# Feed-forward joined to attention and experts in one program block, q, k, v weights split in its last unit, and SSD operands on multiples of 128 bytes

## The edit

In SSD the rows of the B, C and dt weights and of the tile bcd grow from 272 to 288 elements, of which 272 are still used, and five tiles of TensorE operands are allocated ahead of the small ones; with this every operand starts on a multiple of 128 bytes. The feed-forward becomes a set of functions, one for each engine, that run inside the program block of attention and experts, with fixed SBUF places and attention's PSUM banks. In its last unit, from the second token block on, ScalarE and GpSimd split the q, k and v weights, a quarter of one of them behind each hidden tile. The first chunk's transposes are issued ahead of the last down product, and the normalizations of the last two token blocks come behind the last additions and behind attention's first chunk. At the start of the experts, one more group of expert products goes into attention's tail, the router's third part is issued within chunk 14, and its fourth part is cut in two around low_out of chunk 15.

```diff
@@ -359,15 +359,16 @@
     with ExitStack() as ctx:
         k = Kit(nc, ctx, "ssd")
         BC = NH + 2 * NS
+        ROW = BC + NH
         half = NH // 2
         wx_hi, wx_lo = (k.sb(n, [P, IT, DI], F32R) for n in ("wx_hi", "wx_lo"))
-        wb_hi, wb_lo = (k.sb(n, [P, IT, BC], F32R) for n in ("wb_hi", "wb_lo"))
+        wb_hi, wb_lo = (k.sb(n, [P, IT, ROW], F32R) for n in ("wb_hi", "wb_lo"))
         wo_hi, wo_lo = (k.sb(n, [P, IT, DM], F32R) for n in ("wo_hi", "wo_lo"))
         x1 = k.sb("x1", [P, 2, IT, P], F32R)
         xin = (x0, x1)
         z_raw = k.sb("z_raw", [P, IT, P])
         res = k.sb("res", [P, DM])
-        bcd = k.sb("bcd", [P, BC])
+        bcd = k.sb("bcd", [P, ROW])
         bct = k.sb("bct", [P, 2 * NS])
         xf = k.sb("xf", [P, NH, HD])
         xdec = k.sb("xdec", [P, NH, HD])
@@ -376,6 +377,11 @@
         rr = k.sb("rr", [P, DM])
         cb_m = k.sb("cb_m", [P, P])
         tri, strict, ones = (k.sb(n, [P, P]) for n in ("tri", "strict", "ones"))
+        c_hi = k.sb("c_hi", [P, P], F32R)
+        c_two = k.sb("c_two", [P, P], F32R)
+        d_cur = k.sb("d_cur", [P, P])
+        d_lhs = k.sb("d_lhs", [P, P], F32R)
+        d_rhs = k.sb("d_rhs", [P, 4, P], F32R)
         keep = k.sb("keep", [P, NCH])
         dtw = wdt[:, DI:DI + NH]
         dtb, a_pos, d_skip = (per_head[:, i] for i in range(3))
@@ -388,11 +394,6 @@
         row_mask = k.sb("row_mask", [P, 4])
         row_head = k.sb("row_head", [P, 4])
         SIGN, ODD, MINUS, PLUS = (row_mask[:, i:i + 1] for i in range(4))
-        c_hi = k.sb("c_hi", [P, P], F32R)
-        c_two = k.sb("c_two", [P, P], F32R)
-        d_cur = k.sb("d_cur", [P, P])
-        d_lhs = k.sb("d_lhs", [P, P], F32R)
-        d_rhs = k.sb("d_rhs", [P, 4, P], F32R)
         ed = k.sb("ed", [P, 3, NH])
         ek = k.sb("ek", [P, NH])
         stats, mv = k.sb("stats", [P, 6]), k.sb("mv", [P, 2])
...
@@ -1498,7 +988,363 @@
+def ffn_part(nc, t, ident, acc, k, pos, pu, pd, w_qkv, wq_hi, wq_lo, s_whi, s_wlo):
+
+
+    UNITS, NE, F = 4, 16, 4
+    LAST_M = F * NB * UNITS
+    m_ = Map(nc, "ffn", pos)
+    xc_hi, xc_lo = (m_.sb(n, [P, NB, KT, SEQ], F32R) for n in ("xc_hi", "xc_lo"))
+    dn_raw = m_.sb("dn_raw", [P, F, DM])
+    up_raw = m_.sb("up_raw", [P, F, KT, P])
+    up_hi, up_lo = (m_.sb(n, [P, F, KT, P], F32R) for n in ("up_hi", "up_lo"))
+    dn_hi, dn_lo = (m_.sb(n, [P, F, DM], F32R) for n in ("dn_hi", "dn_lo"))
+    h_hi, h_lo = (m_.sb(n, [P, F, SEQ], F32R) for n in ("h_hi", "h_lo"))
+    h_f = m_.sb("h_f", [P, 2, SEQ])
+    cmp1, cmp2 = (m_.sb(n, [P, CPB, NE, NE]) for n in ("cmp1", "cmp2"))
+    wts = m_.sb("wts", [P, NCH, NE])
+    rw_raw = m_.sb("rw_raw", [P, KT, NE])
+    rw = m_.sb("rw", [P, KT, 2 * NE], F32R)
+    rb = m_.sb("rb", [P, NE])
+    lower = m_.sb("lower", [P, NE, NE])
+    lg, pr, sel = (m_.sb(n, [P, CPB, NE]) for n in ("lg", "pr", "sel"))
...
+    def gpsimd(pool, ahead):
...
+        def unit(u, first, last):
+            for tt in range(NB):
+                for f in range(F):
+                    m = F * NB * u + F * tt + f
+                    pool.wait_ge(s_hhi, m + 1)
+                    nc.gpsimd.tensor_tensor(h_lo[:, f], h_f[:, f % 2], raw(h_hi[:, f]), ALU.subtract).then_inc(s_hlo, 1)
+                    if last and tt:
+                        pool.wait_ge(s_whi, F * (tt - 1) + f + 1)
+                        nc.gpsimd.tensor_tensor(wq_lo[tt - 1][:, f], w_qkv[:, f, bass.ts(tt - 1, DM)],
+                                                raw(wq_hi[tt - 1][:, f]), ALU.subtract).then_inc(s_wlo, 1)
+                    if last and tt >= 2 and f == 1:
+                        deviations(tt - 1)
+
+        def deviations(n):
+            pool.wait_ge(s_mv, CPB * n)
+            inverse_deviations(nc, pool, mv[:], rstd[:], minus_half[:], s_eps, s_rstd, n)
+
+        units(pool, unit)
+        deviations(NB - 1)
+        ahead()
+        deviations(NB)
+
+    def scalar(act):
...
+                    if last and tt:
+                        act.wait_ge(s_wq, 16)
+                        act.wait_ge(s_up, F * NB * u + F * tt)
+                        nc.scalar.activation(wq_hi[tt - 1][:, f], w_qkv[:, f, bass.ts(tt - 1, DM)],
+                                             ACT.Copy).then_inc(s_whi, 1)
...
+        units(pe, unit)
+        for f in range(F):
+            if f == F - 1:
+                pe.wait_ge(s_hf, LAST_M - F + 1)
+                ahead()
+            down(LAST_M - F + f, f, NB - 1, UNITS - 1, False)
...
+        units(dve, unit)
+        for f in range(F):
+            if f == F - 1:
+                ahead()
+            add_down(LAST_M - F + f, f, NB - 1, UNITS - 1)
+        for part in range(F):
+            finish(NB - 2, part)
+        return lambda: [finish(NB - 1, part) for part in range(F)]
...
-def attn_experts(nc, t, ident, acc, w_qkv):
+def ffn_attn_experts(nc, t, ident, acc, w_qkv):
...
-        FIRST = ((0, 0), (0, 1), (1, 0))
+        FIRST = ((0, 0), (0, 1), (1, 0), (2, 0))
...
+        at_a = Map(nc, "attn", pos)
+        wq_hi = [at_a.sb(f"wq_hi{i}", [P, KT, DM], F32R) for i in range(3)]
+        qT = at_a.sb("qT", [P, CPB, G, P])
+        wq_lo = [at_a.sb(f"wq_lo{i}", [P, KT, DM], F32R) for i in range(3)]
+        aq, kk = at_a.sb("q", [P, DM]), at_a.sb("k", [P, DM])
+        o_hi, o_lo = (at_a.sb(n, [P, KT, P], F32R) for n in ("o_hi", "o_lo"))
         wp_raw = at_a.sb("wp_raw", [P, KT, DM])
...
+        ffn = ffn_part(nc, t, ident, acc, k, pos, [b[:] for b in (pt, pq, pk, pv)],
+                       [pvk[:, 0], pvk[:, 1], po[:, 0], po[:, 1]], w_qkv, wq_hi, wq_lo, s_whi, s_wlo)
+        f_end = ffn.ends
...
@@ -1698,8 +1557,12 @@
 
         @block.sync
         def _(sp):
+            ffn.sync(sp)
+            sp.wait_ge(f_end["s_ulo"], f_end["weights"])
             sp.dma_start(bias[:], t["proj_b"]).then_inc(s_bias, 16)
+            sp.wait_ge(f_end["s_dlo"], f_end["weights"])
             sp.dma_start(wp_raw[:], t["proj_w"]).then_inc(s_w, 16)
+            sp.wait_ge(f_end["s_norm"], NCH)
             sp.dma_start(rw_raw[:], t["e_router"]).then_inc(s_small, 16)
             sp.dma_start(rb[:], t["e_rb"]).then_inc(s_small, 16)
 
...
@@ -1920,6 +1788,8 @@
                 if n:
                     act.wait_ge(s_qT, n)
                 nc.scalar.activation(aq[:], pq[:], ACT.Relu).then_inc(s_qr, 1)
+                if n == TOKENS_AT + 1:
+                    router_functions(0, 1)
                 turns = AHEAD.get(n, ())
                 if turns:
                     ahead_x(turns[0])
@@ -1939,13 +1809,11 @@
...
@@ -2034,8 +1902,9 @@
                 if not at(n, 0):
                     hidden_high(n - 1, (1, 1), used_by(n - 1, 7))
                     hidden_high(n - 1, (0, 1), used_by(n - 1, 7))
-                take(n, 0, 0, s_e1, 0, 1)
-                take(n, 1, 0, s_e1, 0, 1)
+                if not at(n, 0):
+                    take(n, 0, 0, s_e1, 0, 1)
+                    take(n, 1, 0, s_e1, 0, 1)
                 if at(n, SLOTS):
                     x_high(1, 5)
                     x_high(1, 6)
@@ -2080,10 +1949,8 @@
                 if at(n, SLOTS - 1):
                     x_high(1, 3)
 
-            for i, (kt, w) in enumerate(W_CUTS):
-                if i == 2:
-                    cut_x(0)
-                nc.scalar.activation(wq_hi[:, kt, w], w_qkv[:, kt, w], ACT.Copy).then_inc(s_whi, 1)
+            ffn.scalar(act)
+            cut_x(0)
             for n in range(NCH):
                 chunk(n)
                 if n == 8:
@@ -2108,6 +1975,8 @@
             cut_out(TAIL + 2)
             norm_out(TAIL)
             x_high(0, 3)
+            take(0, 0, 0, s_e1, 0, 1)
+            take(0, 1, 0, s_e1, 0, 1)
             cut_out(TAIL + 3)
             norm_out(TAIL + 1)
             x_high(0, 5)
@@ -2125,6 +1994,7 @@
             def turn_x(n):
                 if n:
                     pe.wait_ge(s_xlo, n)
+                pe.wait_ge(f_end["s_norm"], n + 1)
                 for kt in range(KT):
                     ins = pe.transpose(pt[:, bass.ts(kt, P)], acc[:, n, bass.ts(kt, P)], ident[:])
                 ins.then_inc(s_xT, 1)
@@ -2142,10 +2012,10 @@
             def qkv(i, sem, cut_first):
 
                 if cut_first:
-                    pe.wait_ge(s_wlo, i + 2)
+                    pe.wait_ge(s_wlo, KT * (i + 1))
                 for kt in range(KT):
                     ins = product(pe, (pq, pk, pv)[i][:], (ax_hi[:, kt], ax_lo[:, kt]),
-                                  (wq_hi[:, kt, bass.ts(i, DM)], wq_lo[:, kt, bass.ts(i, DM)]),
+                                  (wq_hi[i][:, kt], wq_lo[i][:, kt]),
                                   kt == 0, kt == KT - 1)
...
@@ -2357,13 +2227,15 @@
                     turn_x(n + 1)
                 if n == 0:
                     pe.wait_ge(s_vones, 1)
+                    pe.wait_ge(f_end["s_acc"], f_end["downs"])
                 add_vk(n, c)
                 if m >= 0:
                     if n == CPB:
```

(116 more changed lines are left out.)

705 lines of the change are left out of this document (250 added, 455 removed).

## The computation

```python
x = layernorm(x + ssd(x))           # Mamba2: in_proj, conv, silu, x_proj, chunked scan, out_proj
x = layernorm(x + ffn_blocks(x))    # 16 blocks of 128 hidden units, the best 4 of each token, GELU
x = layernorm(x + linear_attn(x))   # qkv = x @ w_qkv.T; relu(q), relu(k); 16 heads of 32
x = layernorm(x + experts(x))       # 8 experts, SiLU gate, low-rank terms on 2, weights by a router

def linear_attn(x):                  # q, k, v: (b, head, 32, n)
    v_pad = pad(v, one row of ones)
    vk = einsum('bhen,bhdn->bhed', v_pad, k)
    out = einsum('bhed,bhdn->bhen', vk, q)
    out = out[:, :, :-1] / (out[:, :, -1:] + 1e-15)
    return out @ w_proj.T + b_proj
```

## Where the time went without the edit

| | |
|---|---|
| median of 3 runs | 2426.68 us (2425.67 to 2428.04) |
| profiled execution | 2423.93 us, its span 2422.2 us |
| TensorE busy (PE) | 2297.6 us, 95% of the span |
| VectorE busy (DVE) | 1587.8 us, 66% |
| ScalarE busy (ACT) | 848.9 us, 35% |
| GpSimd busy (POOL) | 719.0 us, 30% |
| mean granted TensorE clock | 0.979 of full speed |
| TensorE busy and clock, 1100 to 1110 us | 5.88 of 10 us, clock 1.00 |
| TensorE busy and clock, 1110 to 1120 us | 1.08 of 10 us, clock 0.53 |
| TensorE busy and clock, 1120 to 1130 us | 8.03 of 10 us, clock 0.62 |

### Profiler output for the unedited kernel

The page is one execution under the profiler, slowest core; times in us unless marked ns, Lnnn a source line. Parts: engine busy times, 40 slices in busy tenths (PEclk is TensorE's granted clock), DMA queues, the critical chain, the costliest instruction groups (busy, mean ns, idle before and its releaser), DMA issues.

```text
span 2422.2 us, 30718 instructions
## 1 busy us (share of the span) xinstructions
PE 2297.6 (95%) x10684; PEld 1865.2 (77%) x10684; DVE 1587.8 (66%) x2366; ACT 848.9 (35%) x1368; POOL 719.0 (30%) x526
## 2 busy tenths in 40 slices
PE   8997999999978999997999799999999999999997
PEld 6786788888866888885887678777778778888885
DVE  5556677677756956666344666667667886666665
ACT  5444222222215322222232344323344444444441
POOL 0002333334421222221121343224323543333331
PEclk9998999999989999998999999999999999999999
DMA  5655222222214001001000121122101121111100
GB/s 200 219 152 156 62 70 69 69 69 69 70 49 174 18 18 35 1 1 40 1 1 1 46 86 53 53 105 79 53 27 53 53 87 52 52 52 52 52 35 35
DMA packets 91012, 155.37 MB, mean 64 GB/s; under 512 B 6288, under 2 KB 55440, under 8 KB 84256
## 3 DMA queue, kind: packets, MB, share of 16 engines
q1 hardware_dynamic: 90912, 154.07, 18.9%
HBM read 114.20 MB, written 39.85 MB: 64 GB/s over the span
## 4 chain that ended last, share of the span: by engine, by line
PE 45%; DVE 5%; issue 2%; ACT 1%; POOL 1%; POOLq 0%; DVEq 0%; ACTq 0%
PE attn_pvk L1482 4%; PE attn_pvk L1483 4%; PE attn_pvk L1484 4%; PE attn_pq L1482 2%; PE attn_pq L1483 2%; PE attn_pq L1484 2%; PE attn_pv L1482 2%; PE attn_po L1482 2%; PE attn_po L1483 2%; PE attn_po L1484 2%; PE attn_pv L1483 2%; PE attn_pv L1484 2%; PE attn_pv L86 1%; PE attn_pv L88 1%; PE attn_pv L87 1%
## 5 line engine op out<-in xcount | busy, mean ns | idle before, releaser
L2482 DVE TENSOR_TENSOR moe_a_lo<-moe_up_raw,moe_a_hi 128x512 fp32r<-128x512 f32 x192 | 183.4, 971 | 154.7 <-ACT moe_a_hi L1952 154.7
L1408 DVE SCALAR_TENSOR_TENSOR acc<-ffn_pd,ffn_wts,acc 128x512 f32<-128x512 f32 x256 | 177.9, 749 | 89.1 <-PE ffn_pd L88 88.7
L1834 POOL TENSOR_TENSOR moe_h_lo<-moe_c_t,moe_h_hi 128x512 fp32r<-128x512 f32 x96 | 128.7, 1341 | 353.1 <-ACT moe_h_hi L1952 353.1
L1482 PE MATMUL attn_pvk<-moe_b_hi,moe_a_hi 128*128 128x512 f32 x512 | 201.5, 394 | 13.5 <-ACT moe_c_last L2077 6.0
L1484 PE MATMUL attn_pvk<-moe_b_hi,moe_a_lo 128*128 128x512 f32 x512 | 200.7, 392 | 0.0
L1483 PE MATMUL attn_pvk<-moe_b_lo,moe_a_hi 128*128 128x512 f32 x512 | 200.3, 391 | 0.0
L1952 ACT ACTIVATE moe_c_t<-attn_pvk 128x512 f32<-128x512 f32 x192 | 113.4, 597 | 186.4 <-PE attn_pvk L1484 184.5
L1102 POOL TENSOR_TENSOR ffn_h_lo<-ffn_h_f,ffn_h_hi 128x512 fp32r<-128x512 f32 x64 | 89.9, 1404 | 279.6 <-ACT ffn_h_hi L1165 279.6
L2004 ACT ACTIVATE moe_c_t<-moe_c_t 128x512 f32<-128x512 f32 x96 | 60.4, 629 | 238.8 <-DVE moe_c_t L2554 238.8
L1952 ACT ACTIVATE moe_a_hi<-moe_up_raw 128x512 fp32r<-128x512 f32 x192 | 116.0, 624 | 56.5 <-POOL moe_up_raw L1804 56.5
L1482 PEld LDWEIGHTS attn_pvk<-moe_b_hi,moe_a_hi 128*128 128x128 f32 x512 | 96.7, 189 | 37.9 <-issue 11.1
(11 more groups left out here) (443 smaller groups left out, 6409.2 us busy)
## 6 DMA issues: line engine op xcount, KB each, us to landing
moe_up_raw<-in_e_up SPq DMA_DIRECT2D x28, 1024.0 KB, 5.8
moe_dn_raw<-in_e_dn SPq DMA_DIRECT2D x28, 512.0 KB, 3.6
xh<-in_out_hi SPq DMA_DIRECT2D x32, 256.0 KB, 2.6
zs<-in_out_z SPq DMA_DIRECT2D x32, 256.0 KB, 3.2
xl<-in_out_lo SPq DMA_DIRECT2D x32, 256.0 KB, 3.4
ssd_z_raw<-zs SPq DMA_DIRECT2D x16, 512.0 KB, 3.9
in_w_raw<-in_in_w SPq DMA_DIRECT2D x4, 1024.0 KB, 7.6
x<-xh SPq DMA_DIRECT2D x8, 512.0 KB, 4.2
```

What stands on the lines that cost most here:

```text
L1408: stt(out=acc[:, ch], in0=pd[:, c], scalar=w, in1=acc[:, ch], op0=ALU.mult, op1=ALU.add).then_inc(s_acc, 1)
L1482: pe.matmul(out, lh, rh, start=first, stop=False, skip_group_check=True)
L1834: tt(h_lo[:, m, tok], src, raw(h_hi[:, m, tok]), ALU.subtract).then_inc(s_hlo, 1)
L2482: tt_(a_lo[q][:], src, raw(a_hi[q][:]), ALU.subtract).then_inc(s_alo, 1)
```

## Expected

TensorE was taken to bound the kernel nearly everywhere; 17.3 + 2.5 + 4.5 + 1.5 - 3 = 22.8 us saved gave a forecast of 2404 us, between 2395 and 2412.

## Measured

Run time went down by 1.2%.

The changed kernel takes 2398.2 us in the median of 4 runs (2397.72 to 2399.52), against 2426.68 before. The ratio is 0.9883, with a 95% interval of 0.9866 to 0.99; the difference of the medians is 28.5 us. The profiled executions have spans of 2422.2 and 2396.0 us and so differ by 26.2 us: the profiled execution of before, at 2423.93 us, was one of the quicker ones.

What follows compares the result with a forecast made beforehand.

Steps and rivals of the forecast that it cites:

- The seam: Feed-forward to attention: 17.3 us from TensorE's idle and slow-clock time, plus some 2.5 us from moving VectorE's normalizing.
- the second term: Feed-forward tail: moving VectorE's normalizing from between the last additions to behind them gives some 2.5 us.
- the first term: From the last feed-forward matmul leaving TensorE to attention's k: 20.6 us, about 3.3 needed at full clock, so 17.3 go.
- The cost that did not come: Last feed-forward unit and attention's first chunk: GpSimd's twelve more blocks and the last two blocks' normalizing cost 3 us.
- The experts' entrance: Attention to experts: moving one router part behind v's copy and more expert matmuls in the tail give about 4.5 us.
- SSD's alignment: SSD output projection, 396 ns a matmul against 391: if alignment explains it, 384 matmuls give 1.9 us; 1.5 counted.

## Review

### Why the prediction was right, and where a term was off

**The main cause.** TensorE bounds this kernel, and between the feed-forward and attention it stood still or ran at half clock for two serial chains: the last additions and normalization, and the splitting of the q, k, v weights into their high and low parts. The changed kernel puts both under matmuls, and that stretch, from the last up matmul of the feed-forward to attention's first k-v product, falls from 45.13 to 25.05 us. These 20.1 us are most of the 26.2 by which the two traces differ (28.5 by the medians; how the other 6 come about is told below). Joining the blocks is only the means: with the blocks joined and the old order kept the kernel took 2420.05 us, the clock fell in the gap as before (0.50 from 1110 to 1120 us, 0.53 before), and the stretch was 44.67 us, 0.5 better than with the clearing of semaphores and the barrier.

**The seam was costed rightly.** 17.3 us were forecast for the gap behind the last feed-forward matmul and the slow clock behind it, and 2.5 for the normalization that stood between the last additions, 19.8 together; 20.1 were measured. From the last up matmul to the last down matmul it was 17.08 us before and 15.14 in the changed kernel, which now has 0.36 us of attention's transposes in it, so the second term was 2.3 us. From the last down matmul to attention's first k matmul it was 20.89 us before and 2.95 after; with the transposes counted back in, the first term was 17.6. The last 0.2 lie between k and the k-v product. The clock's share shows in the twelve q matmuls, 5.28 us before, at a granted clock of 0.50, and 2.72 after, at 1.00. (The forecast took k's start from the chain, which shows it 0.2 us later than the timeline; that is no part of the cause.)

**Neither chain gives the gain alone.** With the split hidden but the normalization in front of attention the kernel took 2418.55 us, and the stretch was 42.04 us. With the normalization hidden and the split after the last addition (and the normalization of the last two blocks one chunk later than in the changed kernel) it took 2407.1 us, and 31.98 us. Over the joined block in its old order (44.67 us) the hidden split alone gives 2.6 us, the hidden normalization alone 12.7, both 19.6. The two are in series and each ends in an idle TensorE, and what remained of either left a low clock for the first products: the q matmuls, 0.23 us apart in the changed kernel, were 0.43 us apart with the old order kept and with the normalization in front, at granted clocks of 0.50 and 0.52, and nine of the twelve with the split in front, at 0.50.

**The cost that did not come.** The forecast took off 3 us, because GpSimd subtracts twelve more blocks in the last unit beside a busy VectorE, and because the last normalizations meet attention's first chunk. This is the step that failed, and with it most of the miss between 22.8 us forecast and 26.2 in the traces. 22 us of the last unit, before and after (columns: stretch and its length, busy us and instructions of TensorE, weight load, VectorE, ScalarE and GpSimd, granted clock, DMA share, GB/s); first the kernel before:

```profile
1065.00:1087.00 22.00, 22.00 (x98) 18.21 (x97) 17.84 (x30) 4.92 (x8) 7.01 (x6) 1.00 0.00 1
```

then the changed kernel:

```profile
1065.00:1087.00 22.00, 22.00 (x99) 18.22 (x98) 17.84 (x30) 7.27 (x14) 12.39 (x11) 1.00 0.01 1
```

ScalarE and GpSimd do 2.4 and 5.4 us more in these 22 us, TensorE is busy without a gap in both, and VectorE has the same 17.84 us. A block of 48 up matmuls with the down products between them takes 21.76 us in both kernels. The whole last unit, from its first to its last up matmul, took 84.10 us before and 84.09 after, and 84.1 again with the split taken out of it. From 1005 to 1089 us, which holds nearly all of it, GpSimd's 16 subtractions for the hidden tiles took 1378 ns each before and 1379 after, and VectorE's additions 751 in both. GpSimd's time came out of its idle time: it waited 42.0 us for hidden tiles between 1040 and 1100 us before, and 24.9 after. And attention's first twelve chunk distances (from one chunk's k-v product to the next one's), which contain the moved normalization, came out 0.35 us shorter together, not longer. What else was off in the sum nearly cancels: the start of the kernel came 1.2 us earlier, and the alignment, taken up below, was worth 1 us less than counted. The Trainium skill, on the page "SBUF — State Buffer", section "SBUF: two separate sides", says that VectorE and GpSimd lock one shared pair of ports against each other, for some of their operations. In this stretch no run shows a price for it: neither of these two means moved by more than 1 ns. VectorE's additions there read one of their two tensors from PSUM, so this says nothing of operations that read both from SBUF.

**The experts' entrance was right.** 4.5 us were forecast from a wait of 4.19 us for v's copy and one of 2.39 for a residual. In the stretch from the 13th chunk's k-v product to the experts' first down product 4.5 us were gained between the two traces. With the old entrance put back alone the changed kernel lost 5.7 us in it and took 2406.07 us, with the wait of 4.2 us back. In the changed kernel the first wait is gone and the residual's is 1.0 us, but one of 0.2 us for the attention output has grown to 1.6.

**SSD's alignment was a wrong reading of a right number.** The forecast took the 5 ns by which the output projection's matmuls are slower than those of the x projection, 396 ns against 391, for a price of alignment, and counted 1.5 us. With the new tiles they are at 395 ns, so 4 of the 5 ns have another cause, which no run looked for. With SSD's tiles put back the kernel took 2399.29 us and the chunks were 29.50 us apart again, instead of 29.47: 0.5 us in all. The Trainium skill's page "SBUF — State Buffer", section "Operand start alignment", asks only for a multiple of the element size and calls this a matter of legality, not of speed; both kernels' operands meet it, and what the step to 128 bytes changed in speed is the 0.03 us a chunk.

**What is spread.** The start of the kernel, before SSD's steady chunks, came out 1.2 us earlier in the trace after, and the stretch from the last SSD state product to the last up matmul of the feed-forward 0.9 us longer. The first unit of the feed-forward is where that arose: 82.34 us before and 83.87 after, with a granted clock of 1.00 and 0.66 in the 5 us behind its first up matmul; 0.6 us were gained in front of it. The kernel with only the normalization put back in front has the changed kernel's code there and took 82.40 us at 1.00, so it is the clock of one execution and not the join. Of kernels with the same code there, the first SSD state product started between 243.9 and 246.3 us. The experts, from their first down product to the end, took 989.6 us before, 989.5 and 989.6 in the changed kernel and the one with the old entrance, and 991.0 to 991.1 in the other five. The medians differ by 2.3 us more than the traces, because the profiled execution of before was 2.75 us under its median and that of after 0.5 under.

### What to carry to other kernels

At a seam between two stages, write down each serial chain that ends before the bounding engine's first instruction, and hide them all: here one alone gave 2.6 us and the other 12.7, both 19.6, while taking away the barrier gave 0.5. Work for the next stage was free here on engines that waited for the bounding one: GpSimd finished its own piece and the added one, some 2.7 us together, within the 5.44 us that TensorE takes for a hidden tile. So compare the added work with that pace, and not with busy shares over the whole kernel. When chains are reordered, look also at the small instructions queued behind them: with the split late, GpSimd's write of 0.10 us of the ones beside v stood behind a normalization that VectorE reached late, and the kernel took 2420.14 us; with the write in front it took 2407.1, and 11.2 of these 13.0 us lie behind the place of the change.

### What the runs showed of the hardware that was not expected

A wait of 4.81 us at the seam cost more than its length. Behind it, in the kernel whose weights are split after the last addition, nine of the q matmuls were 0.43 us apart instead of 0.23, at a granted clock of 0.50, the lower of its two levels, and gave away 1.8 us more; behind a gap of 9.9 us and one of 3.9, with the old order kept, all twelve went at that pace. On the other side, the wait of 0.8 us in the changed kernel's last down products left the clock at 1.00. The Trainium skill's page "TensorE: Matmul & The Clock Gate", section "What's actually happening", gives 1.2 GHz as the clock after idling and 2.4 GHz as that of a busy engine. The two distances in these traces, 1.9 to 1, agree with it nearly.

The way from the first to the last up matmul of the feed-forward took between 340.5 and 343.3 us over the eight traces. The difference arose in its first unit, which was the same code in all joined kernels, and came in three steps: 82.3 to 82.4 us where the granted clock was 1.00 in the 5 us behind the first up matmul, 83.7 to 83.9 where it was 0.66 there, and 85.0 to 85.1 where it was 0.66 there and also fell furthest behind a wait of 4.2 us some 20 us later (0.50 over 5 us, against 0.66 to 0.77 in the other traces). So differences of 2 to 3 us between single traces are no evidence in this kernel, unless they lie in the stretch that was changed.
